# Layer 1 to layer 2 inside the pipeline of a graph network's small networks

## The diff under test

`between` is gone. `mlp_layer` computes layer 2's norm itself, on two more ages of a group: `finish` goes on with the weighted statistics of the result, ScalarE writes the table rows `y` and the scaled state `u`, and VectorE's `fourth` adds them. SP stores both, and the state goes to DRAM as `state`; the first hop of layer 2 loads it into `acc` in eight transfers. The node bias `b2` is no longer added by VectorE: a product of a row of ones with it opens the accumulation in PSUM. In ScalarE's slot the root of the output norm stands before the hidden layer's bias, not after it. ScalarE's slots are written out rather than looped, as VectorE's already were.

```diff
+                    def store(n):
+                        sp.wait_ge(s_add, n + 1)
+                        for view, rows in ((yview, y[n % 2]), (uview, u[n % 2])):
+                            sp.dma_start(view[:, n * G:(n + 1) * G, :], rows).then_inc(s_st[n % 2], 16)
...
                     def second(i, b, g):
                         pe.wait_ge(s_hid, g + 1)
                         if reused(i, b, 1):
-                            pe.wait_ge(s_b2, g)
+                            pe.wait_ge(s_msg, g)
+                        nc.tensor.matmul(xt[:, 0:GC], ones_row[:], b2.rearrange("p k d -> p (k d)"), start=True, stop=False,
+                                         skip_group_check=True)
                         for k in range(G):
                             mm = nc.tensor.matmul(xt[:, k * C:(k + 1) * C], hid[:, k * P:(k + 1) * P], w2,
-                                                  start=True, stop=True)
+                                                  start=False, stop=True, skip_group_check=True)
...
                     def slot(i, b, g):
                         if age(i, b, 0):
                             first(i, b, g)
+                        if age(i, b, 3):
+                            ln_y.root(act, g - 3)
+                        if age(i, b, 0):
+                            turned(i, b, g)
                         if age(i, b, 2):
                             ln_out.root(act, g - 2)
-                            ln_out.apply(act, o[b % 2], o[b % 2], ACT.Identity, g - 2)
+                        if age(i, b, 0):
+                            hidden(i, b, g)
                         if age(i, b, 3):
-                            act.wait_ge(s_out, g - 2)
-                            act.dma_start(oview[:, bass.ds((g - 3) * G, G), :], o[(b - 3) % 2]).then_inc(s_st[(b - 3) % 2], 16)
-                    slots(act, slot)
+                            scaled(g - 3)
+                        if age(i, b, 2):
+                            ln_out.apply(act, o[(g - 2) % 4], o[(g - 2) % 4], ACT.Identity, g - 2)
+                        if age(i, b, 3):
+                            ln_y.apply(act, o[(g - 3) % 4], y[(g - 3) % 2], ACT.Relu, g - 3)
+
+                    def scaled(n):
+
+                        r, f = o[n % 4], n % 2
+                        nc.scalar.activation(quarter[:, slice(n * G, (n + 1) * G)], deg[:, slice(n * G, (n + 1) * G)], ACT.Sqrt, scale=16.0
+                                             ).then_inc(s_root, 1)
+                        act.wait_ge(s_root, n + 1)
+                        if n >= 2:
+                            act.wait_ge(s_st[f], n // 2 * 32)
+                        for k in range(G):
+                            ins = nc.scalar.activation(u[f][:, k, :], r[:, k, :], ACT.Copy,
+                                                       scale=quarter[:, n * G + k:n * G + k + 1])
+                        ins.then_inc(s_u, 1)
+
+                    slots(act, slot, unrolled=True)
...
                     def messages(i, b, g):
                         dve.wait_ge(s_xt, g + 1)
                         nc.vector.tensor_tensor(msg[b % 2], xt[:, 0:GC].rearrange("p (k d) -> p k d", k=G),
-                                                b2.unsqueeze(1).to_broadcast([P, G, C]), ALU.add).then_inc(s_b2, 1)
-                        dve.wait_ge(s_b2, g + 1)
-                        nc.vector.tensor_tensor(msg[b % 2], msg[b % 2], rec[g % 4][:, :, RW:DW], ALU.mult).then_inc(s_msg, 1)
+                                                rec[g % 4][:, :, RW:DW], ALU.mult).then_inc(s_msg, 1)
...
-                        nc.vector.tensor_tensor(o[b % 2], o[b % 2], own, ALU.add).then_inc(s_out, 1)
+                        nc.vector.tensor_tensor(r, r, own, ALU.add).then_inc(s_out, 1)
+                        dve.wait_ge(s_out, g + 1)
+                        ln_y.stats(Chain(dve, s_ydve, g * Norm.WEIGHTED), r, g, rdeg[:, 1, g * G:(g + 1) * G])
+
+                    def fourth(i, b, g):
+
+                        f = b % 2
+                        dve.wait_ge(s_u, g + 1)
+                        ln_y.done(dve, g)
+                        for k in range(G):
+                            ins = nc.vector.scalar_tensor_tensor(u[f][:, k, :], y[f][:, k, :], deg[:, g * G + k:g * G + k + 1],
+                                                                 u[f][:, k, :], ALU.mult, ALU.add)
+                        ins.then_inc(s_add, 1)
...
                         if age(i, b, 0):
                             ln_in.shift(dve, g)
+                        if age(i, b, 4):
+                            fourth(i, b - 4, g - 4)
                         if age(i, b, 3):
                             finish(i, b - 3, g - 3)
...
                             ln_out.shift(dve, g - 2)
+                        if age(i, b, 3):
+                            ln_y.shift(dve, g - 3)
                         if age(i, b, 1):
                             sums(i, b - 1, g - 1)
...
-        between()
-        hop(1, table[0], to_table=table[1], dense=0, places=True)
+        hop(1, table[0], to_table=table[1], dense=0, begin=True)
```

and in `hop`, on SP's queue ahead of the first dense chunk, and on VectorE:

```diff
+                    if begin and a:
+                        for n in range(NT):
+                            cols = slice(n * T // NT, (n + 1) * T // NT)
+                            if n:
+                                sp.wait_ge(s_state, n * 16)
+                            sp.dma_start(acc[:, cols, :], by_partition(state)[:, cols, :]).then_inc(s_state, 16)
...
+                        if begin and a and g % TURN == 0:
+                            dve.wait_ge(s_state, (g // TURN + 1) * 16)
...
+                    if begin and a:
+                        nc.vector.reciprocal(quarter[:], quarter[:]).then_inc(s_cols, 1)
+                        nc.vector.tensor_scalar(floor_[:], deg[:], 16.0 * EPS, None, ALU.mult).then_inc(s_cols, 1)
+                        dve.wait_ge(s_cols, 2)
```

More of the change, by code:

```diff
@@ L171, in program @@
         nodes = dram("nodes", [NP, 2 * C])
-        xd = dram("xd", [E + P, C])
+        state = dram("state", [E, C])
         ident = sb("ident", [P, P])
@@ L932, in __init__ @@
             def __init__(self, a, count, wide, pair):
-                self.a, self.count, self.wide, self.pair = a, count, wide, pair
+                self.a, self.count, self.wide, self.pair = a, count[:, 0:T], wide, pair
                 self.s_col, self.s_firsts, self.s_runs = (ph.sem(n) for n in ("c_col", "c_firsts", "c_runs"))
-                self.diag, self.ends, self.whole = take(P), take(2), take(1)
+                self.diag, self.ends, self.whole = take(P), take(2), count[:, T:T + 1]
             def begin(self, dve):
@@ L1109, in first_hop @@
             tb_fix = take(C)
-            runs = Runs(0, take(T), bank[5], bank[4])
+            runs = Runs(0, take(T + 1), bank[5], bank[4])
             scan = Scan("h", 0, bank[0:NB], bank[7][:, 0:C], bank[6][:, 0:C])
@@ L1229, in _, with hop @@
                     dve.wait_ge(s_acc, NG)
-        def hop(a, source, to_table=None, to_nodes=None, dense=None, base=False, places=False, norm=False):
+        def hop(a, source, to_table=None, to_nodes=None, dense=None, base=False, begin=False, norm=False):
             ph.next()
@@ L1248, in hop @@
             scan = Scan("h", a, bank[0:NB], bank[7][:, 0:C], bank[6][:, 0:C])
-            place = Places(a) if places else None
+            place = Places(a) if begin else None
+            s_state, s_cols = ph.sem("h_state"), ph.sem("h_cols")
             if norm:
@@ L1526, in _ @@
                     scan.begin(dve)
-                    if places:
+                    if begin:
                         place.find(dve)
+                    if begin and a:
+                        nc.vector.reciprocal(quarter[:], quarter[:]).then_inc(s_cols, 1)
+                        nc.vector.tensor_scalar(floor_[:], deg[:], 16.0 * EPS, None, ALU.mult).then_inc(s_cols, 1)
+                        dve.wait_ge(s_cols, 2)
                     for g in range(NG):
@@ L1580, in mlp_layer @@
             s_st = [ph.sem(f"m_st{b}") for b in range(2)]
+            s_ydve, s_root, s_u, s_add = (ph.sem("y_" + n) for n in ("dve", "root4", "u", "add"))
             got_in = [ph.landed(f"got{b}", 16 * 2 * G * NT) for b in range(TURN)]
             (s_w, s_dve, s_dve_out, s_fin, s_stage, s_h, s_turn, s_ht, s_z, s_zb, s_hid, s_xt, s_msg, s_o, s_out,
-             s_b2, s_whole, s_own, s_fix, s_fst, s_dve_fix) = (ph.sem("m_" + n) for n in (
+             s_whole, s_own, s_fix, s_fst, s_dve_fix) = (ph.sem("m_" + n) for n in (
                  "w", "dve", "dve_out", "fin", "stage", "h", "turn", "ht", "z", "zb", "hid", "xt", "msg", "o",
-                 "out", "b2", "whole", "own", "fix", "fst", "dve_fix"))
+                 "out", "whole", "own", "fix", "fst", "dve_fix"))
             cursor[0] = 0
-            w1, w2, b1, b2 = take(P, parts=C), take(C), take(1), take(C)
+            w1, w2, b1, b2 = take(P, parts=C), take(C), take(1), take(G, C, parts=1)
```

(112 more changed lines are left out.)

## The computation

```python
h = jnp.maximum(_layernorm(x), 0.0)
# layer 1
x_t = leaky_relu(h @ W1n + b1n) @ W2n + b2n
e_t = leaky_relu(edge_attr @ W1e + b1e) @ W2e + b2e
msgs = x_t[src] * e_t * dp_scale
out = h + segment_sum(msgs, dst) * res_w
x = x + layernorm(out) * gamma + beta
# layer 2: three rounds of normalized sums, averaged with h itself
h = jnp.maximum(_layernorm(x), 0.0)
...
```

## Baseline

| | us |
|---|---|
| median of three runs | 9309.45 |
| range of the runs | 9309.21 to 9319.24 |
| profiled execution, its own time | 9289.4 |
| its span | 9287.7 |
| VectorE busy in the span | 6317.5 (68%) |
| GpSimd busy | 6683.8 (72%) |
| ScalarE busy | 2573.6 (28%) |
| TensorE busy | 2007.5 (22%) |

### Profiler output for the unedited kernel

The page is one execution under the profiler, slowest core; times in us unless marked ns, Lnnn a source line. Parts: engine busy times, 40 slices in busy tenths (PEclk is TensorE's granted clock), DMA queues, the critical chain, the costliest instruction groups (busy, mean ns, idle before and its releaser), DMA issues. The chain is left out here.

```text
span 9287.7 us, 75104 instructions
## 1 busy us (share of the span) xinstructions
PE 2007.5 (22%) x10154; PEld 1160.3 (12%) x10154; DVE 6317.5 (68%) x29224; ACT 2573.6 (28%) x7534; POOL 6683.8 (72%) x6679
## 2 busy tenths in 40 slices
PE   7599978640000000002344400000000000000000
PEld 4255534320000000001222200000000000000000
DVE  9799989842774444444777778989877898962222
ACT  0011111101220022222444445555432455530000
POOL 7777777777767777777776604777777777777777
PEclk9899999975555555555555555555555555555555
DMA  6222221223432222222222223333322333321110
GB/s 149 49 62 47 47 40 20 64 59 70 108 81 53 62 74 72 74 71 58 73 72 70 70 86 81 91 86 90 78 52 53 79 89 84 92 58 22 22 22 21
DMA packets 1016566, 616.19 MB, mean 66 GB/s; under 512 B 799773, under 2 KB 908124, under 8 KB 1016040
## 3 DMA queue, kind: packets, MB, share of 16 engines
q1 hardware_dynamic: 529320, 292.65, 12.2%
q0 software_dynamic: 213312, 215.45, 10.8%
q10 hardware_dynamic: 273536, 104.48, 4.2%
HBM read 344.29 MB, written 273.58 MB: 67 GB/s over the span
## 5 line engine op out<-in xcount | busy, mean ns | idle before, releaser
L1398 POOL DMA_INDIRECT work<-table,end_idx x3136 | 3072.0, 980 | 1375.2 <-issue 880.1
L1059 DVE SCALAR_TENSOR_TENSOR bank<-bank,same_run,work 128x64 f32<-128x64 f32 x3920 | 1124.5, 287 | 1425.8 <-DMA work<-table,end_idx 1424.5
L314 ACT ACTIVATE work<-work 128x64 f32<-128x64 f32 x4705 | 1600.8, 426 | 408.3 <-DVE work L305 408.3
L1077 PE MATMUL bank<-work,follows 128*128 128x64 f32 x20 | 6.9, 448 | 5374.2 <-DVE work L1073 5374.2
L1063 DVE SCALAR_TENSOR_TENSOR bank<-work,first_run,bank 128x64 f32<-128x64 f32 x3920 | 1096.1, 280 | 0.0
L1651 POOL DMA_INDIRECT acc<-nodes,work x784 | 783.8, 1000 | 315.6 <-issue 222.5
L682 POOL DMA_INDIRECT acc<-node_tab,acc x784 | 767.5, 979 | 258.2 <-issue 258.2
L300 ACT ACTIVATE work<-work 128x14 f32<-128x14 f32 (+2 forms) x535 | 113.7, 212 | 2981.7 <-DVE work L290 2534.7
L273 DVE BATCH_NORM_STATS2 work<-work 128x6 f32<-128x64 f32 x4705 | 633.8, 211 | 162.2 <-DMA work<-s_rec 139.8
L1077 PEld LDWEIGHTS bank<-work,follows 128*128 128x128 f32 x20 | 5.0, 311 | 5375.8 <-DVE work L1073 5375.8
L773 PE MATMUL bank<-work 128*128 128x392 f16 x1552 | 516.5, 333 | 0.0
(11 more groups left out here) (211 smaller groups left out, 7243.7 us busy)
## 6 DMA issues: line engine op xcount, KB each, us to landing
table<-work SPq DMA_DIRECT2D x336, 224.0 KB, 2.0
work<-table,end_idx POOLq DMA_INDIRECT x3136, 2.5
nodes<-zeros ACTq DMA_DIRECT2D x8, 3136.0 KB
work<-lowrow SPq DMA_DIRECT2D x196, 128.0 KB, 3.0
work<-in_x SPq DMA_DIRECT2D x56, 448.0 KB, 3.3
nodes<-work ACTq DMA_DIRECT2D x56, 448.0 KB, 3.6
work<-nodes SPq DMA_DIRECT2D x56, 448.0 KB, 4.8
nodes_out<-work SPq DMA_DIRECT2D x56, 448.0 KB, 2.8
```

Source lines behind the costliest of these rows:

```text
L314: ins = nc.scalar.activation(to[:, j, :], rows[:, j, :], func, scale=self.r[:, j:j + 1], bias=self.b[:, j:j + 1])
L1059: nc.vector.scalar_tensor_tensor(self.at(t), self.at(t - 1), same_run[:, self.a, t:t + 1], rows[:, k, :], ALU.mult, ALU.add).then_inc(self ...
L1398: nc.gpsimd.indirect_dma_start(got[b][:, k, :], None, source, bass.IndirectOffsetOnAxis(ap=end_idx[:, a, t:t + 1], axis=0)).then_inc(got_i ...
```

## Forecast, written ahead of the run

The prediction took the bound to be first a loop between VectorE and ScalarE, then a separate phase. Its terms, -278 + 14 + 10 + 45 = -209 us, gave 9100 us, range 9045 to 9185.

## On the chip

Faster: a run takes 2.9% less time than it did.

The changed kernel takes 9039.47 us in the median of four runs (9028.52 to 9055.22), against 9312.79 us for the kernel before (9309.21 to 9319.24): a ratio of 0.9707, 95% interval 0.969 to 0.9724, or some 273 us less. The profiled execution took 9055.22 us, the longest of the four, with a span of 9053.5 us. Beside the experiments, in another session, the same kernel came to a ratio of 0.9728 (0.9711 to 0.9746), 259 us less.

A forecast was written before the change was run, and what follows sets the result against it.

The forecast's parts named there:

- the merged slot at "about 20.0 us", +14 us: Small networks: ScalarE's chain becomes the loop at about 20.0 us a slot, 0.25 us more in 56 slots, +14 us.
- the term for three sets of seven rows: End of ScalarE's chain in the merged slot: three sets of seven rows at 7.8 us, part of about 20.0 us.
- VectorE's share: VectorE's merged slot: sums 1.4 and statistics 2.3 added, bias add 0.6 and wait 4.8 gone, giving 18.2 us.
- The separate phase at 278 us: Between the layers: GpSimd's wait of 318.2 us is two slots' drain (40 us) and a phase that goes, -278 us.
- One slot more of drain and a longer last row, +10 us: End of the small networks: one slot more of drain and the longer last-row chain cost +10 us.
- The next hop, +45 us: First hop of layer 2: eight serial state transfers, 9.8 us each, precede the first dense chunk; GpSimd stalls, +45 us.
- The case of a slower kernel: New waits between engines add up in turn, a slot takes 25.3 us: +308 for +14, 9394 us; slower given 0.04.

## Review

### Why the prediction was wrong in size and right in direction

**The main cause.** The kernel is 273 us faster (259 in a second session) for two reasons. The separate phase between the layers, 256.6 us from ScalarE's first instruction in it to the next hop's start (5410.62 to 5667.18 us), is gone; a longer drain took back 20.9 us of it and the next hop 33.0. And the slot of the small networks, though it carries the phase's work, got shorter, from 19.70 to 18.46 us, because the output norm's root was moved ahead of the hidden layer's bias: with that order alone put back, a slot took 21.47 us and the kernel came to 9185.68 us, a ratio to before of 0.9886 in place of 0.9728 or 0.9707. With the order alone, in the old kernel, a slot took 17.66 us and the ratio was 0.9878, 111 us less. So the merged work does lengthen the slot, by 1.8 us with late roots in both (19.70 to 21.47) and by 0.8 with early ones (17.66 to 18.46), which is why the merge is worth 105 us with late roots in both and 140 to 160 with early ones (0.9728 or 0.9707 against 0.9878). In the old kernel GpSimd's gathers, at 17.66 us a slot, kept the early root from giving more; in the merged slot there was room for all 3 us of it. The node bias on TensorE was no cause: with it back on VectorE the ratio was 0.9724, against 0.9728.

**The failed step: the merged slot at "about 20.0 us", +14 us.** The loop was named rightly: ScalarE's order closes it, and VectorE waits 0.41 to 0.49 us for it. But the term for three sets of seven rows (the scaled copies, the output norm and the new norm), 7.8 us, was too long. It was priced at 2.5 us a set, which is how long the one set took before, with a store issued by ScalarE inside it:

```profile
4615.01 0.44 ACT L314 ACTIVATE work<-work 128x64 f32<-128x64 f32 x1 [0.23 <-DVE work L305]
...
4615.36 2.08 ACT L314 ACTIVATE work<-work 128x64 f32<-128x64 f32 x6
```

In the merged slot the copies take 1.78 us and the two norms, one right behind the other, 4.73; from the end of the bias (4615.27) to the next input norm's root (4621.72) all three take 6.45 us, with a small root among them. That is 1.35 us less than 7.8. Another quarter of a microsecond came from rounding the sum of the terms, 19.75, up to 20.0; the other terms came to 0.1 us or so more than forecast together. Over 56 slots a gain of 52.6 us in the stretch of the gathers (63.4 counted at VectorE) stood against a forecast loss of 14: 67 us, the whole of the miss and more. Two errors the other way, in the phase and the drain, hid a part of it. VectorE's share, also forecast, was right: its terms add up to 18.1 us (18.2 was written), and 18.46 less its wait is 18.0.

**The separate phase at 278 us.** It was found by taking two slots of drain off GpSimd's wait of 318.2 us. The phase took 256.6 us, which leaves 61.6 us for the drain (the last slots, shortened, and the last row's chain) and the start of the hop: 21 us less to gain.

**One slot more of drain and a longer last row, +10 us.** It was 20.9 us counted from GpSimd's last gather, and 31.7 counted from VectorE's taking up the last group. In the drain less overlaps the chain from the statistics over ScalarE to the sums: VectorE starts the sums of the last groups at 5342.22, 5357.47 and 5372.73 us, 15 us apart, and the last row passes two norms.

**The next hop, +45 us.** The mechanism was right: serial transfers of state ahead of the first dense chunk, VectorE waiting, GpSimd stopping once its four groups are used up. The sizes were not: eight transfers at 9.8 us, estimated from smaller ones, were to take 78 us, and there are seven of 1792 KB, at 6.9 us in the median, some 48 us. GpSimd's stop was 28.4 us and the hop 33.0 longer (30.1 in the second trace of the changed kernel). With the first dense chunk loaded ahead of the state the hop gave 20 to 23 us back.

**The sum.** -278 + 14 + 10 + 45 = -209 was forecast; the traces give -256.6 - 52.6 + 20.9 + 33.0 = -255.3. The case of a slower kernel needed slots of 25.3 us, with the new waits added up in turn. The waits did come, but beside work of TensorE that ScalarE had to wait for anyway: 0.76 us for the new norm's statistics while TensorE transposed (until 4609.66 us), and 1.26 us for the output norm's while it computed the hidden product.

What was not tried is ScalarE's written-out slots by themselves: no run here has them looped in the merged kernel, so their share in the 18.46 us is open.

### What to carry to other kernels

When engines run in order and wait for one another, look for the short operation that one engine does late and another needs early: here a root of 0.21 us held VectorE up for 4.81 us a slot, and moving it by a few lines was worth 111 us by itself and some 147 to 166 with a fuller slot. A phase merged into a pipeline is worth its length less what its work adds to each slot, less the longer drain, less what the next step pays to fetch what the phase had left in place: here 105 to 160 us of 256.6. So time the drain in the trace rather than by counting slots, and price a set of small operations by how they run one behind the other. Loads that serve a later step belong behind the one that the first step waits for; in the same queue they then held up the stores for 28.7 us, and another queue for them was not tried.

### What the runs showed of the hardware

A gather that GpSimd issues while VectorE runs a wide operation with two inputs in SBUF does not finish before that operation has ended; it ends some 0.82 us after it. So it was for 104 of the 107 gathers of the changed kernel's small networks that started during VectorE's operations on 128x896 elements; the other three had started within 0.01 us of the operation and took 0.94 us. GpSimd's and VectorE's rows of the changed kernel show two (timeline):

```profile
4601.95 1.06 DVE L1830 SCALAR_TENSOR_TENSOR work<-work 128x896 f32<-128x896 f32 x1
4602.66 1.16 POOL L1679 DMA_INDIRECT acc<-nodes,work  x1 [0.30 <-issue]
...
4615.17 1.08 DVE L1814 SCALAR_TENSOR_TENSOR acc<-acc 128x896 f32<-128x896 f32 x1
4615.45 1.63 POOL L1679 DMA_INDIRECT acc<-nodes,work  x1 [0.30 <-issue]
```
